# The transposed mask of a graph attention layer: four transposing transfers per batch in place of TensorE transposes and ScalarE copies

### What is the reference?

```python
q, k, v = heads(x @ Wq), heads(x @ Wk), heads(x @ Wv)
scores = jnp.einsum('bhnd,bhmd->bhnm', q, k) / sqrt_dk
scores = jnp.where(adj.astype(bool)[:, None], scores, -jnp.inf)
attn = jax.nn.softmax(scores, axis=-1)
out = jnp.einsum('bhnm,bhmd->bhnd', attn, v)
out = out.transpose(0, 2, 1, 3).reshape(b, n, d)
x = layernorm(x + jax.nn.relu(out) @ Wo)
```

### Which lines change?

`mask_t` is written by four transposing transfers per batch, from `mask` to `mask_t`, each for one block of 128 rows; SyncE issues them behind the second half of the next batch's packs. The TensorE transposes through a PSUM bank and the ScalarE copies out of it go, and so do their places in the tables. The readers of `mask_t` wait for the transfers' semaphore, and VectorE waits for it before it writes the same `mask` buffer again.

```diff
-EARLY = (("x_t", 2), ("mask_t", 1), ("v", 1))
+EARLY = (("x_t", 2), ("v", 1))
-SYNC_JOBS = [("x", 1, 2), ("max", 1, 0), ("pack", 1, 1), ("adj", 1, 2), ("max", 0, 1), ("pack", 0, 2), ("x", 0, 3),
-             ("store", 0, -1), ("residual", 0, 0), ("adj", 0, 3)]
+SYNC_JOBS = [("x", 1, 2), ("max", 1, 0), ("pack", 1, 1), ("turn", 0, 1), ("turn", 1, 1), ("turn", 2, 1),
+             ("turn", 3, 1), ("adj", 1, 2), ("max", 0, 1), ("pack", 0, 2), ("x", 0, 3), ("store", 0, -1),
+             ("residual", 0, 0), ("adj", 0, 3)]
...
+            def turn_mask(b, t):
+
+                if t == 0:
+                    wait_apart(sp, scores_t_ready, b.count(TILES, -TILES), sp_passed)
+                wait_apart(sp, mask_made, b.count(NT, t + 1), sp_passed)
+                sp.dma_start_transpose(mask_t[b.parity][:, :, t * P:(t + 1) * P], mask[b.parity][:, t, :]
+                                       ).then_inc(mask_turned[b.parity], 16)
...
-            def mask_transposed(b, u, _, bank):
-                wait(pe, mask_made, b.count(NT, NT))
-                half = bank[:, :].bitcast(BF16)
-                for mt in (2 * u, 2 * u + 1):
-                    for t in range(NT):
-                        at = (mt % 2) * N + t * P
-                        mm = pe.transpose(half[:, at:at + P], mask[b.parity][:, t, mt * P:(mt + 1) * P], ident_bf[:, :])
-                mm.then_inc(mask_t_ready, 1)
...
-            def copy_mask_t(b, mt, bank):
-                if mt == 0:
-                    wait(act, scores_t_ready, b.count(TILES, -TILES))
-                act.wait_ge(mask_t_ready, b.count(2, mt // 2 + 1))
-                act.copy(mask_t[b.parity][:, mt, :], bank[:, :].bitcast(BF16)[:, mt % 2 * N:(mt % 2 + 1) * N]
-                         ).then_inc(mask_t_copied, 1)
...
             def make_mask(b, t):
 
                 if t == 0:
-                    wait(dve, mask_t_ready, b.count(2, -2))
+                    wait(dve, mask_turned[b.parity], b.count_of_parity(16 * NT, 0))
```

More of the change, by code:

```diff
@@ L112, in run_periods @@
         period(Batch(b))
-EARLY = (("x_t", 2), ("mask_t", 1), ("v", 1))
-SYNC_JOBS = [("x", 1, 2), ("max", 1, 0), ("pack", 1, 1), ("adj", 1, 2), ("max", 0, 1), ("pack", 0, 2), ("x", 0, 3),
-             ("store", 0, -1), ("residual", 0, 0), ("adj", 0, 3)]
+EARLY = (("x_t", 2), ("v", 1))
+SYNC_JOBS = [("x", 1, 2), ("max", 1, 0), ("pack", 1, 1), ("turn", 0, 1), ("turn", 1, 1), ("turn", 2, 1),
+             ("turn", 3, 1), ("adj", 1, 2), ("max", 0, 1), ("pack", 0, 2), ("x", 0, 3), ("store", 0, -1),
+             ("residual", 0, 0), ("adj", 0, 3)]
 EXTRA = [(0, "den", 1, 0, -1), (1, "pv", 0, 0, 0), (1, "max_t", 1, 0, 0), (1, "x_t", 0, 0, 2), (2, "pv", 0, 1, 0),
-         (3, "mask_t", 0, 0, 1), (4, "out", 0, 0, -1), (7, "out", 0, 1, -1), (8, "out", 1, 0, -1),
[5 rows of a table removed]
+         (4, "out", 0, 0, -1), (7, "out", 0, 1, -1), (8, "out", 1, 0, -1), (8, "out", 1, 1, -1), (9, "x_t", 1, 0, 2),
[4 rows of a table added]
 SHORT = [(job, part, rel) for _, job, part, piece, rel in EXTRA if job != "pv" and piece == 0]
[L132 to L135, removed]
+SCALAR_EXTRA = [(1, "max_t", 1, 0), (2, "x_t", 0, 2), (9, "x_t", 1, 2), (11, "evac", 0, 0), (12, "qk", 0, 2),
+                (14, "qk", 1, 2), (17, "max_t", 0, 1), (19, "rows", 0, -1), (20, "v", 0, 1), (23, "rows", 1, -1),
+                (23, "rows", 2, -1), (24, "v", 1, 1), (28, "rows", 3, -1), (28, "qk", 2, 2), (31, "qk", 3, 2),
+                (31, "evac", 1, 0)]
 GPSIMD_EXTRA = [(0, "attn", 1, -1), (13, "rstd", 0, -1), (15, "attn", 0, 0)]
@@ L215, in graph_attention @@
         max_t_ready = sem("max_t_ready")
-        mask_t_ready = sem("mask_t_ready")
         v_ready = sem("v_ready")
@@ L228, in graph_attention @@
         max_copied = sem("max_copied")
-        mask_t_copied = sem("mask_t_copied")
         v_copied = sem("v_copied")
@@ L235, in graph_attention @@
         mask_made = sem("mask_made")
+        mask_turned = [sem(f"mask_turned{p}") for p in range(2)]
         w_lo_made = sem("w_lo_made")
@@ L276, in graph_attention @@
         SHORT_READ = {"x_t": (x_lo_copied, 2), "qk": (lo_copied, 4), "max_t": (max_copied, 2),
-                      "mask_t": (mask_t_copied, 4), "v": (v_copied, 2), "out": (residual_added, 2),
+                      "v": (v_copied, 2), "out": (residual_added, 2),
                       "den": (den_turned, 2)}
@@ L316, in wait_short_bank @@
                     s, per = SHORT_READ[job]
-                    wait(eng, s, period.plus(rel).count(per, per // 2 * (part + 1) if job == "mask_t" else part + 1))
+                    wait(eng, s, period.plus(rel).count(per, part + 1))
                     return
@@ L359, in store @@
                 sp.dma_start(out_v[b.index], y[:, :, :]).then_inc(out_stored, 16)
-            jobs = {"x": load_x, "adj": load_adj, "pack": lay_out, "max": lay_out_max, "residual": load_residual,
-                    "store": store}
+            jobs = {"x": load_x, "adj": load_adj, "turn": turn_mask, "pack": lay_out, "max": lay_out_max,
+                    "residual": load_residual, "store": store}
             def period(b):
@@ L414, in scores_transposed @@
                     if n < 2 * HG:
-                        pe.wait_ge(mask_t_copied, b.count(NT, NT))
+                        pe.wait_ge(mask_turned[b.parity], b.count_of_parity(16 * NT, 16 * NT))
                 mm = pe.matmul(bank[:, :], k_pack[b.parity][0:ROWS + 1, g * HG + i, t * P:(t + 1) * P],
@@ L512, in _ @@
             jobs = {"x_t": x_transposed, "qk": project_qk, "v": project_v, "max_t": max_transposed,
-                    "mask_t": mask_transposed, "out": project_out, "den": denominators}
+                    "out": project_out, "den": denominators}
             def period(b):
@@ L565, in seed @@
                         act.wait_ge(bits_set, 1)
-                        act.wait_ge(mask_t_copied, b.count(NT, NT))
+                        act.wait_ge(mask_turned[b.parity], b.count_of_parity(16 * NT, 16 * NT))
                     wait(act, probs_ready, b.count(TILES, bank_before(n) + 1))
@@ L609, in normalise_rows @@
                                scale=rstd[:, t:t + 1]).then_inc(normed, 1)
-            jobs = {"x_t": copy_x_hi, "qk": copy_hi, "v": copy_v, "max_t": copy_max, "mask_t": copy_mask_t,
+            jobs = {"x_t": copy_x_hi, "qk": copy_hi, "v": copy_v, "max_t": copy_max,
                     "evac": copy_pv, "rows": normalise_rows}
@@ L625, in period @@
                         if after == pos and b.plus(rel).exists:
-                            half = part // 2 if job == "mask_t" else part
-                            bank = None if job in ("evac", "rows") else bank_of(job, half, b.plus(rel))
+                            bank = None if job in ("evac", "rows") else bank_of(job, part, b.plus(rel))
                             jobs[job](b.plus(rel), part, bank)
```

### What did one profiled run look like?

One profiled execution on the slowest core, in us unless ns is written; L12 is line 12 of the kernel. 1 busy time (PEld: TensorE's weight loads), 2 busy tenths in 40 slices (PEclk: granted clock), 3 DMA queues, 4 the chain that ended last, 5 costly groups with the idle time before them and its releaser, 6 DMA issues.

```text
span 752.1 us, 13171 instructions
## 1 busy us (share of the span) xinstructions
PE 719.3 (96%) x4024; PEld 427.5 (57%) x4024; DVE 566.0 (75%) x1477; ACT 630.5 (84%) x1220; POOL 534.5 (71%) x430
## 2 busy tenths in 40 slices
PE   6799999999999999999999999999999999999983
PEld 5454566556655565566656655665556556655422
DVE  3687688787878788787878878787878879786412
ACT  2249898989898998989899898989899898989761
POOL 4008796978788696978879696878869697888811
PEclk8779999999999999999999999999999999999896
DMA  6755653636546462645656363654646264440101
GB/s 200 163 127 127 155 127 85 176 79 159 150 99 183 115 175 76 171 114 126 155 127 183 85 175 81 159 149 100 182 114 176 75 168 117 113 112 1 57 29 56
DMA packets 63301, 94.37 MB, mean 125 GB/s; under 512 B 4768, under 2 KB 30368, under 8 KB 63232
## 3 DMA queue, kind: packets, MB, share of 16 engines
q1 hardware_dynamic: 62144, 92.49, 48.4%
q10 hardware_dynamic: 1088, 1.05, 0.4%
HBM read 34.60 MB, written 8.39 MB: 57 GB/s over the span
## 4 chain that ended last, share of the span: by engine, by line
PE 88%; ACT 4%; issue 2%; DVE 2%; POOL 2%; DMA 1%; POOLq 0%; ACTq 0%; DVEq 0%
PE ps_st L416 18%; PE ps_s L399 16%; PE ps_pv L432 15%; PE ps_short L466 11%; PE ps_short L507 7%; PE ps_short L479 6%; PE ps_short L445 4%; PE ps_st L420 4%; PE ps_short L487 2%; PE ps_short L455 2%; PE ps_short L497 2%; ACT probs_t L558 2%; ACT ps_st L568 1%; POOL probs_sum L762 1%; DVE ps_s L653 1%
## 5 line engine op out<-in xcount | busy, mean ns | idle before, releaser
L653 DVE CUSTOM_DVE_ANT_0 ps_s<-ps_s,mask 128x512 f32<-128x512 f32 x512 | 353.1, 698 | 112.2 <-PE ps_s L399 105.1
L558 ACT ACTIVATE probs_t<-ps_st 128x512 f32<-128x512 f32 x512 | 304.4, 606 | 63.5 <-PE ps_st L416 51.7
L762 POOL TENSOR_TENSOR probs_sum<-probs_sum,probs_t 128x512 f32<-128x512 f32 x248 | 315.8, 1304 | 5.5 <-ACT probs_t L558 1.0
L416 PE MATMUL ps_st<-q_pack,k_pack 97*128 97x512 f32 x512 | 232.7, 457 | 6.3 <-ACT ps_st L568 6.2
L399 PE MATMUL ps_s<-k_pack,q_pack 96*128 96x512 f32 x512 | 231.7, 453 | 4.7 <-DVE row_max L653 4.0
L568 ACT CAST ps_st<-mask_t 128x512 f32<-128x512 bf16 x384 | 231.6, 603 | 2.1
L762 POOL TENSOR_TENSOR probs_sum<-probs_t 128x512 f32<-128x512 f32 x124 | 154.9, 1282 | 73.3 <-ACT probs_t L558 73.3
L416 PEld LDWEIGHTS ps_st<-q_pack,k_pack 97*128 97x128 f32 x512 | 97.8, 192 | 109.8 <-ACT ps_st L568 50.8
L432 PE MATMUL ps_pv<-probs_t,v_sb 128*32 128x512 f32 x1024 | 130.6, 605 | 0.0
L399 PEld LDWEIGHTS ps_s<-k_pack,q_pack 96*128 96x128 f32 x512 | 100.7, 197 | 20.9 <-DVE row_max L653 12.3
L773 POOL TENSOR_TENSOR attn_t<-attn_t,inv_t 128x512 f32<-128x512 f32 x32 | 41.0, 1281 | 48.7 <-DVE inv_t L694 48.7
(11 more groups left out here) (100 smaller groups left out, 814.7 us busy)
## 6 DMA issues: line engine op xcount, KB each, us to landing
adj_in<-in_adj SPq DMA_DIRECT2D x32, 512.0 KB, 4.0
q_pack<-hi_q SPq DMA_DIRECT2D x64, 256.0 KB, 4.2
k_pack<-hi_k SPq DMA_DIRECT2D x64, 256.0 KB, 5.5
q_pack<-lo_q SPq DMA_DIRECT2D x32, 256.0 KB, 3.8
k_pack<-lo_k SPq DMA_DIRECT2D x32, 256.0 KB, 6.0
y<-in_x SPq DMA_DIRECT2D x16, 512.0 KB, 3.6
out<-y SPq DMA_DIRECT2D x16, 512.0 KB, 2.9
x_in<-in_x SPq DMA_DIRECT2D x30, 256.0 KB, 5.1
```

The source lines that it names most:

```text
L416: mm = pe.matmul(bank[:, :], k_pack[b.parity][0:ROWS + 1, g * HG + i, t * P:(t + 1) * P], q_pack[b.parity][0:ROWS + 1, g * HG + i, :], sta ...
L558: act.activation(probs_t[:, slot_of(g, t), i, :], ps_st[n % ST_BANKS][:, :], ACT.Exp, scale=SCALE).then_inc(probs_ready, 1)
L653: dve.tensor_tensor_reduce(ps_s[n % 2][:, :], ps_s[n % 2][:, :], mask[b.parity][:, t, :], 1.0, -3.0e38, ALU.add, ALU.max, row_max[b.parity ...
L762: ins = pool.tensor_tensor(probs_sum[g][:, i, :], so_far[:, i, :], probs_t[:, slot_of(g, t), i, :], ALU.add)
```

### How fast was the old version?

| | before |
|---|---|
| time, median of 3 runs | 752.78 us (752.77 to 754.17) |
| profiled execution | 753.94 us, span 752.1 us |
| PE (TensorE matmul) busy | 719.3 us, 96% |
| ACT (ScalarE) busy | 630.5 us, 84% |
| DVE (VectorE) busy | 566.0 us, 75% |
| POOL (GpSimd) busy | 534.5 us, 71% |
| chain that ended last | PE 88%, ACT 4%, issue 2%, DVE 2%, POOL 2%, DMA 1% |
| main DMA queue | 62144 packets, 92.49 MB, 48.4% of 16 engines |
| packs `q_pack<-hi_q`, `k_pack<-hi_k` | 256 KB each in the page's count, 4.2 and 5.5 us from issue to landing |
| `adj_in<-in_adj` | 512 KB, 4.0 us from issue to landing |

### What was predicted before the run?

The prediction took TensorE to set the pace: 15 x 1.4 = 21 us from its removed transposes plus 2 us from copies and earlier seeds, 752.8 - 23 = 730 us, range 716 to 764.

### Did it help?

The kernel now needs 1.2% less time.

| | before | after |
|---|---|---|
| time, median of 4 runs each, side by side | 753.40 us (752.77 to 754.17) | 741.45 us (740.65 to 742.35) |
| ratio of the two | | 0.988, interval 0.9837 to 0.9923 |
| profiled execution | 753.94 us, span 752.1 us | 742.35 us, span 739.8 us |
| PE busy | 719.3 us, 96% | 704.5 us, 95% |
| ACT busy | 630.5 us, 84% | 601.7 us, 81% |

What follows compares the result with a forecast made beforehand.

Steps and rivals of the forecast that it cites:

- TensorE bounds the kernel, so work taken from it gives time: Steady stretch: TensorE sets the pace, busy for 96% of the span, with 88% of the last-ending chain on it.
- One group costs 0.69 us of TensorE, two 1.4 us per batch: Mask transposes on TensorE: weight loads stop 0.28 us, then the group runs 405.03 to 405.44; two groups per batch.
- All that TensorE is spared comes back as time: Fifteen of the sixteen batches, outside the start-up: TensorE gets back 15 x 1.4 = 21 us.
- ScalarE's four copies give 2 us in all: ScalarE's mask copies, some 2.2 us per batch: ended waits and earlier seeds could give up to 12 us; 2 counted.
- The transfers land before anyone needs them: SyncE queue: four 128 KB transfers per batch behind the last pack land before 418, at near the packs' rate; nobody waits.
- The slower case: SyncE queue: transfers of about 5 us each delay first scores some 3 us per batch, about 775 us; slower 0.28.

### Why was the prediction right in its direction and wrong in its size?

The main cause: the change took 1.03 us per batch of work from TensorE, which sets the pace, but only 0.66 us of it shortened the batch (the period of the steady stretch fell from 42.99 to 42.32 us). The other 0.38 us or so became a wait for GpSimd, because one of the two removed groups of transposes stood just ahead of the output projection, whose input `attn_t` had only just been in time. With GpSimd's product moved ahead of one addition, and nothing else, the period fell from 42.32 to 42.05 us and the kernel took 735.4 us, where the kernel before took 750.0 us beside it.

- **TensorE bounds the kernel, so work taken from it gives time: right.** With both groups of eight transposes put back into the changed kernel as work that nobody reads, the period was 42.99 us again, as before the change.
- **One group costs 0.69 us of TensorE, two 1.4 us per batch: wrong, and the first step that failed.** The 0.69 us was the time in which weight loads stood still (0.28 us) plus the time to the next weight load. The matmuls ran on meanwhile: before, TensorE was busy for all of the twelve periods' 515.83 us, so the 0.28 us was no loss. In the chain the group takes 0.47 us, and the score behind it 0.05 us more than others: some 0.51 us, 1.03 us for the two. With the second group put back alone the period rose by 0.53 us. The size of a term is to be read from the chain, not from the idle time of the weight loads. The Trainium skill's page "Perfetto Trace Analysis", section "Tensor Engine Instruction (MATMUL, LD_WEIGHTS)", says that the profiled end of a TensorE instruction is a model and not a measurement. No run here tests that model, but the trace shows that lengths of records can't be added up: a mask transpose's record is 219 ns long, and eight of them pass in 0.47 us.
- **All that TensorE is spared comes back as time: wrong, and the second step that failed.** The prediction looked at the waits of before, and before there was none of weight for `attn_t`: it ended 0.36 us ahead of the projection. GpSimd's additions and the product `attn_t` took 6.25 us before and after, so `attn_t` came no earlier behind the score that starts this path. Taking 0.51 us away in that stretch, just in front of the projection, used up the slack and left TensorE idle for 0.15 us; and as the first weights could then not be loaded ahead, the projection took another 0.24 us. The same eight transposes cost 0.13 us per batch when put back there, and 0.53 us when put back at the second group's place.
- **ScalarE's four copies give 2 us in all: wrong.** With the copies away and TensorE's work put back, the period was that of the kernel before, 42.99 us. (Whether the copies would cost time with TensorE's work gone is open: no run has them without the transposes.) The 12.6 us in which the row-maximum transposes' weights waited for a copy were idle time of the weight loads alone; in the chain these transposes follow their neighbours without a gap and take 0.53 us, before as after.
- **The transfers land before anyone needs them: right.** They landed 4.8 us after their issue (median), nobody waited for them, and with the transfers of all but two batches left out the period stayed at 42.32 us. The slower case, four transfers in a row of 5 us each that hold up the queue, did not come: 4.8 us is the time to landing, but they were issued 1.2 us apart and overlap.

The forecast was 15 batches of 1.4 us and 2 us for the copies, 23 us. Less 5.55 (15 x 0.37, as the two groups cost 1.03 and not 1.4 us), less 5.7 (15 x 0.38, the wait), less the 2 of the copies, it leaves 9.75 us; 15 x 0.66 = 9.9. The measured 12 us have some 2 us more, which lie at the start and the end. There the granted clock differed too, as a mean between its levels of 1.2 and 2.4 GHz: 0.55 of full speed before and 0.64 after from 30 to 40 us into the span, behind 10 us in which TensorE was busy for 6.5 and 6.4 us; 0.87 and 0.91 from 700 to 720. How much of these 2 us the change itself brought stays open: no run tells it apart.

### What carries over to other kernels?

Before work is taken from the engine that sets the pace, look at the first instruction behind it that needs another engine, and at how early that input arrives: here 0.36 us of slack against 0.51 us of work removed turned most of one half of the gain into a wait, while the same work far from such a point gave its full worth. Read the cost of TensorE work from the chain in order of time, not from the idle time of its weight loads. And when a new wait shows, try to move the late producer earlier before moving the consumer later: here the first gave 0.28 us per batch, and the second cost 0.30, because it met another wait.

### What did the runs show of the hardware?

- Eight 128x128 bf16 transposes in a row took 0.47 us of TensorE on the chain, 58 ns each, though each record is 219 ns long; the same row put back far from the wait cost 0.53 us of the period. The Trainium skill's page "TensorE: Matmul & The Clock Gate", section "Part 4: PE-mode transpose", has about 390 ns in isolation and about 275 ns in one kernel, which compares with the single record; for a row of them behind other matmuls the measurement here decides.
- A weight load that has to wait is no longer hidden: a wait of 0.15 us for `attn_t` made the four matmuls of the projection take 1.10 us and not 0.86, so it cost 0.39 us. The first weight load began 0.03 us ahead of its matmul there, and 0.23 us ahead of it in the kernel before.
- The transposing transfers moved 128 KB each in 544 packets of about 241 bytes. Between the run without those of fourteen batches and the changed kernel the DMA queue's packet time rises from 49.9% of 739.2 us to 58.1% of 739.8 us: 60.9 us of all 16 engines for 7.35 MB. If all of the rise is theirs, that is 121 GB/s, an estimate from these two profiles; the queue without them, eight of the transfers still in it, moves 93.54 MB in 368.9 us, 254 GB/s. The Trainium skill's page "Advanced Engine Details and Errata", section "X-Bar Transpose (TRN2)", calls transposing transfers as fast as ordinary ones and expects 350 to 400 GB/s; by the estimate these, from one SBUF tile to another, were not. It cost the period nothing, with the queue at 58.1%.
